# Dense edge weights four quads ahead, dense products begun in their own chunk, and separate PSUM banks for the last three transforms

### Which function is being tuned?

```python
x = _layernorm(x + _L0_gnn_ref(x, edge_index, conv_w, conv_b, lin_w, lin_b))
# second layer
W = jnp.einsum('rb,bio->rio', w_comp, bases)
msg = x[edge_src] * edge_norm[:, None]
agg = jax.ops.segment_sum(msg, edge_type * N + edge_dst, num_segments=R * N)
out = jnp.einsum('rni,rio->no', agg.reshape(R, N, -1), W)
x = _layernorm(x + out)
```

### Which lines change?

Four quads of the first group run before the first tile (eight half-quads on TensorE, with their one-hots and evictions), and from then on each chunk works on quads 4 to 13, of which 10 to 13 are the next group's first four. Each chunk begins its own group's dense products at tile 22 (11 of them) and the next chunk does the other 14 beside its first 14 tiles. `finish_dense` goes from the chunk's end to tile 18 of the next, the dense sums' copy and normalisation move with it, and VectorE and TensorE no longer wait for the first layer's last normalised rows before those first quads. The short last chunk is written out: two dense products after each of its tiles, the last `finish_dense` in bank 6, the last `finish` in bank 7, and the last rows go out from a place of their own.

```diff
+    QA = 4
+    DJ = 22
+    DLEFT = NBLK - (TPB - DJ)
...
-                        at = 8 * k + 4 * w
+                        at = 8 * (k % QD) + 4 * w
...
-                    for k in range(QD):
-                        if k == 0 and rank >= 2:
-                            act.wait_ge(s_dp, c - 1)
-                        evict(c, k, half)
-                        if k < QD - 2:
+                    end = QA + QD if following else QD
+                    for k in range(QA, end):
+                        evict(c, k, half if k < QD else 1 - half)
+                        if k == 2 * QA and rank >= 1:
+                            copy_dense(c - 1)
+                        if k + 2 < end or following:
                             onehots(c, k + 2)
-                        elif following:
-                            onehots(c + 1, k + 2 - QD)
-                        if k == 0 and rank >= 2:
-                            root_dense(c - 2)
-                        if k == QD - 2 and rank >= 1:
+                        if k == QD + 1 and rank >= 1:
+                            root_dense(c - 1)
+                        if k == QD + 2 and rank >= 1:
                             root(c - 1)
-                            copy_dense(c - 1)
 
                 onehots(0, 0)
                 onehots(0, 1)
+                for k in range(QA):
+                    evict(0, k, 0)
+                    onehots(0, k + 2)
                 chunk(0, 0, 0)
                 chunk(1, 1, 1)
                 with act.Fori(1, DH // 2) as i:
@@ -954,8 +958,9 @@
                     chunk(i * 2 + 1, 2, 1)
                 chunk(DH - 1, 2, 0, following=False)
                 root_dense(DH - 2)
+                root(NCHK - 2 - 1)
+                copy_dense(DH - 1)
                 root(NCHK - 2)
-                copy_dense(DH - 1)
                 root_dense(DH - 1)
...
-            dve.wait_ge(s_x1, NUB)
...
-                def quad(c, k, head):
-
-                    if not head or k >= 2:
+                def quad(c, k):
+
+                    if k >= QA:
                         dve.wait_ge(s_sb, c * (2 * QD) + (2 * k - 2))
+                    elif k >= 2:
+                        dve.wait_ge(s_sb, 2 * k - 2)
...
+                def norm_last():
+                    dve.wait_ge(s_fs, NCHK)
+                    link(V.reciprocal(fst[:, 9:10], fst[:, 8:9]))
+                    V.tensor_scalar(gat[:, 0, :], ystage[:, 1, :], fst[:, 6:7], fst[:, 9:10], ALU.subtract, ALU.mult).then_inc(s_y, 1)
+
+                def chunk(c, rank, following=TPB):
+
+                    end = QA + QD if following == TPB else QD
+                    for q in range(TB):
+                        if q == 0:
+                            quad(c, QA)
+                        moving(c, q, rank == 0)
                         if q == 0 and rank >= 1:
-                            indices(c, 1, count)
+                            indices(c, 1)
                             upper(c - 1)
-                            indices(c, 2, count)
-                        if full:
-                            for k in range(1, QD):
-                                if STEP.index(2 * k) - 1 in range(BT * q, BT * q + BT):
-                                    quad(c, k, rank == 0)
-                        if q == 2 and rank >= 2:
-                            stats_dense(c - 2)
-                        if q == (8 if full else last) and rank >= 1:
-                            ahead_of(c, HB if full else 2)
-                        if q == (5 if full else last) and rank >= 2:
-                            norm_dense(c - 2, rank == 2)
+                            indices(c, 2)
+                        for k in range(QA + 1, end):
+                            if STEP.index(2 * (k - QA)) - 1 in range(BT * q, BT * q + BT):
+                                quad(c, k)
+                        if q == 8 and rank >= 1:
+                            ahead_of(c, HB)
+                            if rank == 1:
+                                dve.wait_ge(s_x1r, 48)
+                            stats_dense(c - 1)
                         if q == 7:
                             indices(c + 1, 0, following)
-                        if q == (9 if full else last):
+                        if q == 9:
                             if rank >= 1:
-                                if rank == 1:
-                                    dve.wait_ge(s_x1r, 48)
                                 stats(c - 1)
-                            if full:
-                                if rank == 0:
-                                    dve.wait_ge(s_mu, c * TB + HB)
-                                lower(c)
-                        if q == (10 if full else last) and rank >= 1:
+                            else:
+                                dve.wait_ge(s_mu, c * TB + HB)
+                            lower(c)
+                        if q == 10 and rank >= 1:
+                            norm_dense(c - 1, rank == 1)
                             norm(c - 1, rank == 1)
+                for k in range(QA):
+                    quad(0, k)
                 chunk(0, 0)
                 chunk(1, 1)
-                chunk(2, 2)
-                rolled(3, NCHK - 2, 7, lambda c: chunk(c, 3))
-                chunk(NCHK - 2, 3, following=LTILES)
-                chunk(NCHK - 1, 3, count=LTILES, following=0)
-                lower(NCHK - 1)
-                dve.wait_ge(s_mu, (NCHK - 1) * TB + -(-LTILES // BT))
+                rolled(2, NCHK - 2, 7, lambda c: chunk(c, 2))
+                chunk(NCHK - 2, 2, following=LTILES)
+                C = NCHK - 1
+                moving(C, 0, False)
+                indices(C, 1, LTILES)
+                upper(C - 1)
+                for q in range(1, -(-LTILES // BT)):
+                    moving(C, q, False, min(BT, LTILES - BT * q))
+                ahead_of(C, 2)
+                stats(C - 1)
+                lower(C)
+                dve.wait_ge(s_mu, C * TB + -(-LTILES // BT))
                 V.tensor_tensor(aggf[:, :, 0:ABOVE], accN[2][:, :, 0:ABOVE], aggf[:, :, 0:ABOVE], ALU.add).then_inc(s_af, 1)
-                stats_dense(DH - 1)
+                norm(C - 1, False)
+                stats_dense(DH - 1, 6)
                 norm_dense(DH - 1, False)
-                stats(NCHK - 1)
-                norm(NCHK - 1, False)
+                stats(C, 7)
+                norm_last()
...
-                pe.wait_ge(s_x1, NUB)
...
-                def finish(c, rank):
-                    pe.wait_ge(s_af, c + 1)
-                    if rank >= 2:
-                        pe.wait_ge(s_dv, c)
+                def finish(c, bank=3):
                     for b in range(NB):
-                        last = T.matmul(ps[:, 3, 0:D], aggf[:, b, :], basesS[:, b, :], start=(b == 0), stop=(b == NB - 1))
+                        last = T.matmul(ps[:, bank, 0:D], aggf[:, b, :], basesS[:, b, :], start=(b == 0), stop=(b == NB - 1))
                     last.then_inc(s_fin, 1)
 
-                def finish_dense(h):
+                def finish_dense(h, bank=3):
                     pe.wait_ge(s_da, h + 1)
-                    pe.wait_ge(s_fv, h + 1)
                     for b in range(NB):
-                        last = T.matmul(ps[0:DN, 3, 0:D], aggD[:, b, :], basesS[:, b, :], start=(b == 0), stop=(b == NB - 1))
+                        last = T.matmul(ps[0:DN, bank, 0:D], aggD[:, b, :], basesS[:, b, :], start=(b == 0), stop=(b == NB - 1))
                     last.then_inc(s_df, 1)
 
-                def chunk(c, rank, half, count=TPB):
-                    full = count == TPB
-                    if full:
-                        half_quad(c, 0, rank == 0)
-                    def opened(bank):
-
-                        n = 2 if rank >= 1 and full else NB * P
-                        T.matmul(ps[:, bank, 0:n], zeros[:, 0:P], zeros[:, 0:n], start=True, stop=False, skip_group_check=True)
+                def opened(bank, n=2):
+
+                    T.matmul(ps[:, bank, 0:n], zeros[:, 0:P], zeros[:, 0:n], start=True, stop=False, skip_group_check=True)
+
+                def chunk(c, rank, half, following=True):
+                    end = 2 * (QA + QD) if following else 2 * QD
+                    half_quad(c, 2 * QA)
                     if rank >= 1:
                         pe.wait_ge(s_low, c)
-                    opened(0)
+                    opened(0, 2 if rank >= 1 else NB * P)
                     if rank == 0:
-                        opened(2)
-                    for j in range(count):
-                        if full and j == HB * BT:
+                        opened(2, NB * P)
+                    for j in range(TPB):
+                        if j == HB * BT:
                             if rank >= 1:
                                 pe.wait_ge(s_fold, c)
-                            opened(1)
-                        tile(c, j, count)
+                            opened(1, 2 if rank >= 1 else NB * P)
```

(75 more changed lines are left out.)

### Where does the old version spend its time?

How to read it: one execution, slowest core, us unless ns; L and a number is a source line. 1 busy time by engine, 2 the same in 40 slices (tenths; PEclk the granted TensorE clock), 3 DMA queues, 4 the chain that set the end, 5 groups by cost and what they waited for, 6 DMA issues and landing times.

```text
span 1202.4 us, 21071 instructions
## 1 busy us (share of the span) xinstructions
PE 1075.3 (89%) x6601; PEld 832.2 (69%) x6604; DVE 834.9 (69%) x1992; ACT 684.3 (57%) x1716; POOL 543.3 (45%) x579
## 2 busy tenths in 40 slices
PE   2578888899999999937899999999999999999997
PEld 1565555566445644736788888888888888888885
DVE  4789899986366568765675776676676577677663
ACT  1698898984000300156666666666666666666660
POOL 6061000000331000017777777777777777777770
PEclk9778999999999999978999999999999999999999
DMA  6162000001000101032222222222221221222220
GB/s 168 29 229 91 1 2 1 1 1 54 19 20 8 54 1 58 6 104 66 53 56 55 58 56 56 54 55 56 54 55 51 54 54 50 56 52 55 54 54 12
DMA packets 49206, 60.46 MB, mean 50 GB/s; under 512 B 15255, under 2 KB 38841, under 8 KB 48502
## 3 DMA queue, kind: packets, MB, share of 16 engines
q0 software_dynamic: 17456, 36.02, 11.4%
q1 hardware_dynamic: 31686, 23.61, 6.7%
HBM read 46.30 MB, written 8.49 MB: 46 GB/s over the span
## 4 chain that ended last, share of the span: by engine, by line
PE 68%; DVE 12%; issue 7%; ACT 5%; DMA 3%; SPq 2%; POOL 2%; DVEq 1%; ACTq 0%; POOLq 0%
PE ps L1444 19%; PE ps L1591 17%; PE ps L1585 15%; PE ps L1571 12%; DVE arena L1064 8%; ACT dinv_all L903 2%; SPq L624 2%; POOL arena L777 2%; PE ps L1433 1%; PE ps L1601 1%; DMA arena<-x_scratch,arena 1%; DMA dinv_col<-dinv_scratch 1%; DVE arena L1217 1%; PE ps L1421 1%; ACT dinv_all L910 1%
## 5 line engine op out<-in xcount | busy, mean ns | idle before, releaser
L777 POOL DMA_INDIRECT arena<-x_scratch,arena x503 | 475.8, 946 | 199.7 <-issue 142.3
L1444 PE MATMUL ps<-arena,u 125*128 125x480 fp8e5 (+1 forms) x1575 | 358.4, 354 | 1.2 <-ACT arena L831 1.2
L1262 DVE SCALAR_TENSOR_TENSOR u<-ps,arena 128x200 f32<-128x200 f32 x600 | 213.5, 418 | 174.5 <-PE ps L1585 166.2
L1585 PE MATMUL ps<-u,dinv_all 128*125 128x200 f32 x1200 | 257.5, 337 | 32.7 <-DVE u L1262 18.6
L1591 PE MATMUL ps<-arena 125*128 125x320 f32 x750 | 262.2, 434 | 0.0
L1571 PE MATMUL ps<-hT,arena 128*128 128x192 f32 x1006 | 244.8, 334 | 18.0 <-DMA arena<-x_scratch,arena 17.7
L1585 PEld LDWEIGHTS ps<-u,dinv_all 128*125 128x125 f32 x1200 | 211.8, 189 | 70.2 <-issue 39.6
L918 ACT COPY arena<-ps 125x400 f32<-125x400 f32 x300 | 143.6, 487 | 193.2 <-PE ps L1585 192.7
L1444 PEld LDWEIGHTS ps<-arena,u 125*128 125x128 bf16 x1575 | 152.5, 97 | 108.1 <-ACT arena L831 1.7
L1571 PEld LDWEIGHTS ps<-hT,arena 128*128 128x128 f32 x1006 | 181.0, 192 | 50.1 <-DMA arena<-x_scratch,arena 21.1
L1064 DVE TENSOR_TENSOR arena<-arena 128x2048 bf16<-128x2048 bf16 (+2 forms) x158 | 188.7, 1254 | 12.7 <-PE ps L1433 9.5
(11 more groups left out here) (172 smaller groups left out, 657.6 us busy)
## 6 DMA issues: line engine op xcount, KB each, us to landing
arena<-x_scratch,arena POOLq DMA_INDIRECT x503, 2.5
arena<-hT SPq DMA_DIRECT2D x3, 1562.5 KB, 7.1
edge_scratch<-arena SPq DMA_DIRECT2D x5, 403.0 KB, 5.0
arena<-in_x_dram SPq DMA_DIRECT2D x1, 1562.5 KB
dinv_all<-dinv_scratch SPq DMA_DIRECT2D x1, 1562.5 KB, 8.4
h_scratch<-hT SPq DMA_DIRECT2D x1, 1562.5 KB, 7.3
first_term_scratch<-arena SPq DMA_DIRECT2D x1, 1562.5 KB
arena<-first_term_scratch SPq DMA_DIRECT2D x1, 1562.5 KB
```

The costliest lines, as they stand in the source:

```text
L777: nc.gpsimd.indirect_dma_start(out=gat[:, j, :], out_offset=None, in_=x1_d, in_offset=bass.IndirectOffsetOnAxis(ap=idxg[:, j:j + 1], axis= ...
L1262: ins = V.scalar_tensor_tensor(movD[:, k % 2, i, :, :], ps[:, 4:5, 0:CODES].broadcast_to([P, NB, CODES]), hiD[:, ds(c * (4 * QD) + (4 * k ...
L1444: return T.matmul(ps[:, agg_bank(l, c), 0:CW[c]], u[0:BLK, s, k, :], region[:, s, 0:CW[c]], start=(first and s == 0 and k == 0), stop=(end ...
L1585: last = T.matmul(ps[0:BLK, 6 + w, at:at + NB * CODES], hotD[:, k % 2, i, :], movD[:, k % 2, i, :, :].rearrange("p b v -> p (b v)"), start ...
```

### How long did it take before?

| | before |
|---|---|
| time, median of 3 runs | 1204.48 us (1204.44 to 1205.79) |
| the profiled execution's own time | 1204.63 us |
| its span in the trace | 1202.4 us |
| TensorE matmul busy | 1075.3 us, 89% |
| VectorE busy | 834.9 us, 69% |
| ScalarE busy | 684.3 us, 57% |
| GpSimd busy | 543.3 us, 45% |

### What did the forecast say?

The prediction took TensorE to bound the kernel from the first row gather to the end. Its terms summed as 1204.5 - 5.4 - 5.9 - 0.3 - 3 = 1190 us (rounded), range 1182 to 1198 us.

### Faster or slower?

Run time went down by 1.7%.

The changed kernel took 1186.32 us (median of 4 runs, 1182.11 to 1187.31) beside 1205.13 us before (4 runs): a ratio of 0.9828, 95% interval 0.9807 to 0.9848.

A forecast was written before the change was run, and what follows sets the result against it.

The forecast's parts named there:

- ScalarE falling behind with its one-hots: At chunk ends: ScalarE used to fall behind, TensorE waiting 13.1 us for one-hots and 5.7 us for VectorE.
- TensorE bounds the layer, and gathers pace only the first chunk: From the first row gather to the end: TensorE sets the time; GpSimd's gathers pace only the first chunk, where TensorE idles.
- the gathers' floor: GpSimd's 503 gathers, one about every 1.25 us, need some 629 us from 534.5 us, ending near 1164 us.
- Eight half-quads ahead of the first tile take 5.4 us off the path: Four quads hide in the 8.40 us wait before the first tile; the last full chunk loses 8 x 0.68 = 5.4 us.
- Eleven dense products out of the last chunk give 5.9 us: Short last chunk keeps 14 of 25 dense products, saving 11 x 0.54 = 5.9 us; first chunk has gaps for them.
- The banks give 0.3 us: At the last three transforms: separate banks gain only 0.3 us, as VectorE and ScalarE still do the normalisations in turn.
- Shorter waits at the chunk ends give 3 us: Dense products slow the chunk ends, cutting TensorE's waits; some return in the middle of the chunk, 3 us gained.
- the predicted 14.6 us: Whole kernel: the total gain forecast, 5.4 + 5.9 + 0.3 + 3 us off 1204.5 us.

### Why was the prediction right in its number and wrong in its parts?

**Main cause.** At each chunk end of the kernel before, TensorE stood still because VectorE made the next chunk's first quad of weights only after it had normalised a finished chunk, and for that waited for ScalarE's square root. Moving that normalisation behind the quad, with all dense work left where it was, cut chunks 1 to 14 from 595.1 to 577.3 us and the whole from 1204.14 to 1190.86 us. The prediction had put this stall on ScalarE falling behind with its one-hots. The change does not shorten that chain: in the trace it puts more matrix work beside it, and chunks 1 to 14 fall to 575.8 us, where the gathers set the pace (with a third of them left out the changed kernel took 564.8 us there). The other part is the stretch from the short last chunk to the end, 27.8 to 21.7 us: the chunk has 14 dense products instead of 25, and the last three transforms no longer wait for the additions that read the bank of the one before.

VectorE at a chunk end of the kernel before (square root waited for, normalisation, then the quad), and TensorE in the same trace:

```profile
1089.85 0.16 DVE L1315 RECIPROCAL arena<-arena 128x1 f32<-128x1 f32 x1 [1.70 <-ACT arena L922]
1090.14 0.35 DVE L1318 TENSOR_SCALAR arena<-arena 128x128 f32<-128x128 f32 x1
1091.23 1.43 DVE L1262 SCALAR_TENSOR_TENSOR u<-ps,arena 128x200 f32<-128x200 f32 x4 [0.74 <-DVE arena L1318]
...
1090.18 1.10 PE L1608 MATMUL ps<-arena 128*80 128x128 f32 x8
1092.89 0.94 PE L1585 MATMUL ps<-u,dinv_all 128*125 128x200 f32 x4 [1.61 <-ACT dinv_all L910]
```

The quad ends at 1092.66 (1091.23 + 1.43) and TensorE goes on at 1092.89. The releaser that the row names is a one-hot of ScalarE (line 910) which ended last by the profile, for the quad after; those that this half-quad needs had ended at 1089.63 us. With the normalisation moved, that wait was gone although ScalarE's one-hots were as before. The same spot in the changed kernel:

```profile
1081.64 0.16 DVE L1321 RECIPROCAL arena<-arena 128x1 f32<-128x1 f32 x1 [2.85 <-ACT arena L925]
1081.84 0.43 DVE L1324 TENSOR_SCALAR arena<-arena 128x128 f32<-128x128 f32 x1
1083.02 1.43 DVE L1268 SCALAR_TENSOR_TENSOR u<-ps,arena 128x200 f32<-128x200 f32 x4 [0.74 <-PE ps L1599]
...
1083.03 0.70 PE L1605 MATMUL ps<-arena 125*128 125x320 f32 x2
1084.68 0.94 PE L1599 MATMUL ps<-u,dinv_all 128*125 128x200 f32 x4 [0.94 <-DVE u L1268]
```

Here too TensorE goes on 0.23 us after the quad's end (1083.02 + 1.43 = 1084.45). VectorE waits even longer for the square root, 2.85 us. From the eviction that the square root stands behind (ScalarE's rows at 1087.23 and 1078.95 us) to TensorE's next half-quad are 5.66 us before and 5.73 us in the changed kernel: the chain is as long as it was. TensorE now has dense products up to the chunk's end and stands for 0.94 us instead of 1.61. Which of the change's moves brings this, the dense products there or the dense transform's leaving, was not tried apart.

The Trainium skill says on the page PSUM — Partial Sum Buffer, section Engine vs sequencer instructions, that the queues of ScalarE, VectorE and GpSimd are strict FIFO. The trace agrees for VectorE: the quad started at 1091.23 us, 0.74 us after the end of a normalisation that had nothing to do with it. The Trainium skill says on the page Perfetto Trace Analysis, section Optimization Strategy, that the same gap coming back over a stretch can mean too little buffer space for the next tile; here the gap of 1.6 us went away with the normalisation moved and no buffer added.

**Point by point.**

- *TensorE bounds the layer, and gathers pace only the first chunk.* Right for the kernel before: with a third of the gathers left out of chunks 1 to 14 it still took 589.2 of 595.1 us there. Wrong for the changed kernel: it fell from 575.8 to 564.8 us in that experiment, and GpSimd issues its 503 gathers at 1.251 us each from first to last. The prediction had worked out the gathers' floor and didn't ask whether the change would reach it.
- *Eight half-quads ahead of the first tile take 5.4 us off the path.* They do hide (the first tile comes 9.8 us after the first gather, 9.2 before), but in the changed kernel their room was not on the path: with eight half-quads put back into its last full chunk the layer took 0.3 us more, since TensorE otherwise waits there 3.9 us for rows. What they would give alone in the kernel before was not tried. (In the kernel before TensorE did half a quad ahead of its 8.40 us wait for the first rows, and not, as the prediction read, one quad; the count of eight is not touched by that.)
- *Eleven dense products out of the last chunk give 5.9 us.* The work did leave, but from the start of the short last chunk to its first transform the time fell by 4.6 us (16.4 to 11.8), and TensorE now waits 1.13 us in it for gathered rows. The first chunk, which takes 11 in, grew by 2.0 us, where the prediction had it free.
- *The banks give 0.3 us.* From the first of the last three transforms to the end the time fell by 1.5 us (11.4 to 9.9). With one bank put back into the changed kernel it was 11.2 us, 0.9 of which the last transform lost at a granted clock of 0.50; so the banks give between 0.4 and 1.3 us, not settled closer. The last transform starts 1.4 us earlier with them, but VectorE takes up its result only at 1180.98 us, 1.03 us after its end (1178.79 + 1.16), behind the dense group's normalisation.
- *Shorter waits at the chunk ends give 3 us.* This is the term that was mis-sized. Chunks 1 to 14 fell by 19.4 us, and moving the normalisation alone took off 17.8. The prediction had read 18.8 us of waits in that stretch and counted a sixth of them, on the grounds that some would return in the middle of the chunk. None of TensorE's waits for VectorE did: the 11.0 us of them in the changed kernel are 12 waits of about a microsecond, all at chunk ends; 4.7 us for rows came in. And the waits were not the whole price of the stalls. With the normalisation alone moved TensorE's idle time in the stretch fell by 12.5 us (23.1 to 10.6), and the same products took 5.3 us less. In the changed kernel idle time fell by 6.5 us and busy time by 12.9, of which the prediction's count gives the eight half-quads 5.4.

That the predicted 14.6 us and the measured 18.8 us of the medians are near each other is in part luck: a gain was counted for the half-quads that the gathers swallow, and most of the gain at the chunk ends was left out. From the first gather on, the two traces differ by 23.4 us (19.4 + 6.1 - 2.0, with rounding). The stretch in front of it took 534.5 us in the one and 541.0 in the other; over all traces it took 534.5 to 542.6 us in kernels built on the one before and 534.7 to 541.0 in those built on the changed one, so its 6.5 us are not the change's.

### What carries over to other kernels?

When the busiest engine stands at the same spot of every round, follow the engine that feeds it back through its own order: a step that waits for a third engine, placed in front of the feeding step, holds it, and the releaser that a wait names may only be the one that happened to end last. Moving that one step was worth 17.8 us in chunks 1 to 14, where rebuilding the schedule around it brought 19.4 (13.3 and 18.8 us of the whole time). And work out the pace of the next slowest engine first: once the gathers (33 x 1.25 = 41.3 us a chunk) set the pace, work taken off TensorE was worth 0.3 of its 5.4 us.

### What did the runs show of the hardware?

Some of the stalls cost more than their length. One stretch of about a chunk in the kernel before, and one in the changed kernel; columns are the stretch, its length, the engines' busy us, the granted clock of TensorE, the DMA share and GB/s:

```profile
747.00:790.00 43.00, 41.20 (x210) 36.11 (x209) 28.56 (x91) 27.66 (x71) 32.48 (x35) 0.96 0.21 54
...
790.00:832.00 42.00, 40.33 (x214) 35.07 (x213) 28.92 (x93) 28.19 (x73) 31.85 (x34) 1.00 0.21 56
```

```profile
752.00:794.00 42.00, 41.14 (x221) 36.28 (x220) 29.14 (x94) 28.50 (x73) 31.64 (x35) 1.00 0.21 54
```

In three of the fourteen stretches of the kernel before the granted clock was 0.96, a short time at the lower level of 1.2 GHz; in the fourteen of the changed kernel, and in those of the kernel with the normalisation moved, it was 1.00. A mean of 0.96 over 43 us is an estimated 0.04 x 43 = 1.7 us of lost work, some 5 us for the three, about the 5.3 us by which the same products got faster with the normalisation moved. In the kernel before with a third of the gathers left out, the first half-quad after one stall of 1.65 us took 1.60 us, and after another of 1.62 us it took 0.94:

```profile
710.99 1.60 PE L1587 MATMUL ps<-u,dinv_all 128*125 128x200 f32 x4 [1.65 <-ACT dinv_all L912]
...
754.89 0.94 PE L1587 MATMUL ps<-u,dinv_all 128*125 128x200 f32 x4 [1.62 <-ACT dinv_all L912]
```

So of two stalls of nearly the same length one was followed by slower products and the other was not.
